# An attention kernel with a data-dependent list of key tiles: the skip of the general loop moved ahead of the last first-pair work, one optional pair fewer

### What is the reference?

```python
x = x + tanh(g_xattn) * xattn(layernorm(x), ctx, mask, ...)   # x (16, 56, 256), ctx (16, 1500, 256)
x = x + tanh(g_ffn) * ffn(layernorm(x), router, experts)      # 8 experts, top 2
# in xattn, 16 heads of 16:
scores = clip(q @ k.T / 4, -50, 50)
scores = where(attend, scores, -10000.0)
scores = clip(scores, -50.0, 50.0)          # a masked key weighs exp(-50), not 0
probs = softmax(scores)
delta = layernorm(clean(rs * clean(ctx_of(probs, v) @ Wo.T + bo)))
```

### What does the change do?

`NOPT` goes from 4 to 3, so that the list has 11 pairs (22 tiles) ahead of the general loop, not 12. On TensorE and VectorE the branch over the general loop stands ahead of the fourth first pair's p times v (`first_pv(3)`), and of its sums (`first_sums(3)`) and two context sums. On ScalarE three context sums that stood ahead of the general loop stand behind the exponentials of the three optional pairs, one behind each. Every index that is written as `NOPT + n` moves with it.

```diff
-NOPT = 4
+NOPT = 3
 LAST = NOPT + 7
 NLIST = LAST + 1
 NTAIL = NLIST + SURE
@@ tensor
             pe.wait_ge(counted, 1)
+            rest_pairs()
             first_pv(3)
-            rest_pairs()
             for i in range(NOPT):
                 early_pairs(i)
@@ scalar
-            sums_of(range(1, 6))
+            sums_of(range(1, 3))
 
             act_e.wait_ge(count_out, 1)
             act_e.wait_ge(counted, 1)
@@
             rest_exps()
             for i in range(NOPT):
                 early_exps(i)
+                sums_of([3 + i])
@@ vector
+            dve.wait_ge(counted, 1)
+            tiles = count_of(dve)
+            rest_pairs()
             first_sums(3)
             for n in range(2):
                 sum_all(*DVE_SUMS[n])
 
-            dve.wait_ge(counted, 1)
-            tiles = count_of(dve)
-            rest_pairs()
             for i in range(NOPT):
                 early_pairs(i)
```

### What did one profiled run look like?

One profiled execution on the slowest core, in us unless ns is written; L12 is line 12 of the kernel. 1 busy time (PEld: TensorE's weight loads), 2 busy tenths in 40 slices (PEclk: granted clock), 3 DMA queues, 4 the chain that ended last, 5 costly groups with the idle time before them and its releaser, 6 DMA issues.

```text
span 243.2 us, 7204 instructions
## 1 busy us (share of the span) xinstructions
PE 218.3 (90%) x2756; PEld 188.5 (78%) x2756; DVE 176.1 (72%) x456; ACT 146.3 (60%) x242; POOL 66.1 (27%) x138
## 2 busy tenths in 40 slices
PE   0689799539999999999999989899999989999993
PEld 0568688428888888888888868897699879899992
DVE  0788854971446899866877887979399989946754
ACT  1747667993555779969974797053645566324110
POOL 3372000020154442110000220163964987100000
PEclk9999999967999999999999999999999999999999
DMA  6999811157881289998899300021010000100101
GB/s 196 317 430 404 292 51 43 45 201 311 285 342 51 62 323 329 346 412 317 250 369 412 133 0 3 6 48 32 3 32 6 0 4 0 38 0 3 39 0 38
DMA packets 12867, 37.53 MB, mean 154 GB/s; under 512 B 2320, under 2 KB 10016, under 8 KB 10528
## 3 DMA queue, kind: packets, MB, share of 16 engines
q1 hardware_dynamic: 11728, 36.13, 41.7%
q10 hardware_dynamic: 1008, 0.92, 1.4%
q0 software_dynamic: 96, 0.00, 0.0%
HBM read 35.14 MB, written 0.92 MB: 148 GB/s over the span
## 4 chain that ended last, share of the span: by engine, by line
PE 65%; DVE 9%; ACT 7%; POOL 7%; issue 6%; DMA 3%; SPq 1%; DVEq 0%; ACTq 0%; POOLq 0%
PE bank L542 13%; PE bank L822 12%; PE bank L549 11%; PE bank L837 7%; PE bank L559 7%; POOL x_sb L518 6%; PE bank L570 6%; DMA x_sb<-x_dram 3%; ACT p L924 3%; PE bank L690 2%; PE bank L534 2%; PE bank L527 1%; ACT ctx_all L936 1%; DVE normed L1147 1%; ACT normed L943 1%
## 5 line engine op out<-in xcount | busy, mean ns | idle before, releaser
L924 ACT ACTIVATE p<-bank,mask_bias,mask_scale 125x896 f32<-125x896 f32 x38 | 39.8, 1097 | 25.5 <-PE bank L559 25.5
L822 PE MATMUL bank<-rowsT,gate_up 128*128 128x224 f32 x256 | 53.6, 354 | 0.0
L542 PE MATMUL bank<-ctx_pair,wk 128*128 128x250 f32 x152 | 40.5, 411 | 11.7 <-DMA ctx_pair<-ctx_dram 8.3
L822 PEld LDWEIGHTS bank<-rowsT,gate_up 128*128 128x128 f32 x256 | 48.0, 190 | 1.8 <-issue 0.3
L542 PEld LDWEIGHTS bank<-ctx_pair,wk 128*128 128x128 f32 x152 | 29.3, 203 | 17.0 <-issue 12.1
L549 PE MATMUL bank<-wv,ctx_pair 128*125 128x256 f32 x152 | 36.7, 384 | 0.0
L1178 DVE TENSOR_SCALAR p<-p 125x912 f32<-125x912 f32 x38 | 27.4, 737 | 11.9 <-ACT p L924 11.9
L837 PE MATMUL bank<-down,act 128*112 128x256 f32 x128 | 33.0, 383 | 0.8 <-DVE act L1478 0.6
L518 POOL TENSOR_TENSOR x_sb<-x_sb,p 112x128 f32<-112x128 f32 x64 | 31.2, 518 | 8.9 <-ACT p L1057 7.5
L1049 ACT ACTIVATE silu<-bank 128x224 f32<-128x224 f32 x32 | 11.4, 358 | 36.1 <-PE bank L822 36.1
L549 PEld LDWEIGHTS bank<-wv,ctx_pair 128*125 128x125 f32 x152 | 29.1, 192 | 4.5
(11 more groups left out here) (159 smaller groups left out, 284.8 us busy)
## 6 DMA issues: line engine op xcount, KB each, us to landing
ctx_all<-ctx_dram SPq DMA_DIRECT2D x13, 1500.0 KB, 8.5
ctx_pair<-ctx_dram SPq DMA_DIRECT2D x38, 125.0 KB, 5.2
gate_up<-ctx_dram SPq DMA_DIRECT2D x3, 1500.0 KB, 10.4
gate_up<-gate_up_dram SPq DMA_DIRECT2D x1, 2048.0 KB, 12.6
down<-down_dram SPq DMA_DIRECT2D x1, 1024.0 KB, 14.6
num<-acc SPq DMA_DIRECT2D x16, 57.0 KB
x_sb<-x_dram SPq DMA_DIRECT2D x2, 448.0 KB, 6.8
out_dram<-x_sb SPq DMA_DIRECT2D x4, 224.0 KB, 2.3
```

The lines of the kernel that those rows point to most:

```text
L542: mm = nc.tensor.matmul(bank[:, K_BANK, 2 * TT * m:2 * TT * (m + 1)], wk[:, k, P * m:P * (m + 1)], tile[:, :, k, :], start=(k == 0), stop= ...
L822: mm = nc.tensor.matmul(bank[:, GU_BANK[s], CHUNK * g:CHUNK * (g + 1)], gate_up[:, e, k, g, :], rowsT[:, k, CHUNK * c:CHUNK * (c + 1)], st ...
L924: nc.scalar.activation(p_tile[:, t].rearrange("t (j n) s -> t j n s", j=4)[:, :, :, 0:S], bank[0:TT, 0:4, DEN * t:DEN * (t + 1)].rearrange ...
```

### How long did it take before?

| what | before |
|---|---|
| time, median of 3 runs | 245.41 us (245.33 to 249.86) |
| time of the profiled execution | 245.03 us |
| its span | 243.2 us |
| TensorE matmul busy | 218.3 us, 90% |
| VectorE busy | 176.1 us, 72% |
| ScalarE busy | 146.3 us, 60% |
| share of TensorE in the chain that ended last | 65% |
| granted TensorE clock, 44 to 50 us | 1.00 |
| the same, 50 to 54 us | 0.61 |
| the same, 54 to 60 us | 0.69 |
| the same, 60 to 82 us | 1.00 |
| DMA share, 60 to 82 and 82 to 110 us | 0.54 and 0.88 |

### What was predicted before the run?

TensorE's own order was taken to bound the kernel where the change acts; 2.6 (hole) + 0.6 (clock) + 0.9 (useless p times v) - 1.0 (ScalarE) - 0.2 (streams) = 2.9 us less, giving 242.5 us, within 240.6 to 245.2.

### Faster or slower?

The edit saved 0.97% of the run time.

The kernel with the change takes 243.38 us (median of 20 executions) against 245.44 us for the kernel before (median of 20). The ratio of its time to before's is 0.9903, 95% interval [0.9874, 0.9933], that is 2.4 us less (0.0097 x 245.44), from 1.6 to 3.1.

The account below looks back on a forecast made before the run.

Parts of the forecast that it names:

- the hole: TensorE, 3.40 us of "issue" behind the fourth first pair's p times v: some 2.6 us expected back.
- the clock: First k projection, 3.67 us for a usual 1.89: shorter hole may keep clock up, worth up to 1.8, counted 0.6.
- ScalarE's wait: Behind the first optional pair, a context sum (1.45 us) and its read (0.19) before the k copy: about 1.0 us lost.
- two jumps of like price: Hole of 3.40 us on TensorE laid to jumps over the general loop and one absent optional pair; both go.
- The useless p times v of the absent pair: TensorE, absent optional pair: its p times v goes with 22 tiles or fewer, 0.93 us gained.
- the slack of 1.59 us: ScalarE's k copy ends at 68.95 us, is needed at 70.54; the sum was said to just fit.
- Nothing later gives it back: After the first stretch: no later loss of the 2.9 us gained, since pairs, sums and transfers move together.
- The strongest other side: Late sums hold SyncE, pair fetches land late, TensorE waits 2 us for several pairs; about 248 us (slower over 2%: 0.04).
- the 0.2 us counted for them: Context streams 5 to 7 released up to 8 us later by the sums, DMA queues half idle: 0.2 us lost.

### Why was the prediction right, and where its terms were off?

The prediction said 242.5 us, within 240.6 to 245.2, same within 2%. Measured: 243.38 us, by the ratio 2.4 us less where 2.9 was forecast. The direction and the main mechanism held; the terms for the hole, the clock and ScalarE's wait were mis-sized, and a later loss was missing.

**The main cause of the measured gain.** TensorE stood still for 3.40 us behind the last first pair's p times v while it jumped over a general loop that this input does not need; in the changed kernel it jumps in the 3.25 us in which it waits for VectorE anyway, and the k projection follows at once. With the branch moved alone, the stretch from that p times v to the first straight-line pair fell from 22.29 to 19.75 us and the time by 1.1% (ratio 0.9889, [0.9824, 0.9954]). With the shorter list alone the hole was still 1.92 us; the stretch fell to 20.07 us all the same and the time by 0.9% (0.9909 [0.9869, 0.9948]), by 0.82 us on the way from p times v to the k projection, 0.93 us of a p times v that is no longer done, and 0.47 us of better clock. By time, then, each half alone has about what both have together; it is the timeline that shows which of them closes the hole.

**The hole.** Forecast: 2.6 of 3.40 us back. In the whole change 3.14 us were back in one profile (0.26 us left) and all 3.40 in the other. The picture of two jumps of like price was wrong: the branch over the loop alone closes the hole with the absent pair's jump still in place. The Trainium skill, "Runtime: NRT & Kernel Launch", section "Instruction fetch mechanics", says that a taken branch to a target outside the window of pages that the instruction memory holds has to wait for a DMA fetch of that page. The traces agree by their times: the queue of the kind "instruction" of the kernel before moved 0.38 MB in 23 packets, 16.5 KB each (0.38 MB / 23), and one of them stands at each hole. Before, it started at 50.66 us, just behind p times v (which ended at 50.38), took 1.19 us, and TensorE went on at 53.79. With the shorter list alone it started at 49.87 and TensorE went on at 52.50, with the sums alone moved 52.37 and 55.37. With the branch moved alone it started at 47.96, and in the two profiles of the whole change at 49.37 and 47.39: each time inside the 3.25 us of waiting for VectorE, and no hole followed. This queue before, in the hole (50.38 to 53.79 us), and with the branch moved alone, in the wait for VectorE (46.32 to 49.57 us), as packets, MB, share of 16 engines:

```profile
q8 instruction: 1, 0.02, 2.2%
...
q8 instruction: 1, 0.02, 2.1%
```

So the hole ends 2.6 to 3.1 us behind the start of such a packet, and moving the branch moves the packet. Since "issue" names no cause, that TensorE waited for this fetch is still a reading of times, and what fills the 1.6 to 1.9 us from the packet's end to TensorE's next matmul is not shown.

**The clock.** Forecast: 0.6 us gained by a shorter hole. This is the step that failed: the shorter hole did not keep the clock up. Against their full-clock lengths (0.93, 1.89 and 1.73 us) the last first p times v and the first k and v projections lost 2.1 us before the change (1.06, 3.67 and 1.92 us). In the whole change they lost 2.75 us in one profile (1.89, 3.63, 1.78) and 1.8 us in the other (1.70, its stop of 0.26 left out, 2.91 and 1.73). The 3.25 us of waiting ahead of that p times v were left as they were, and a granted clock of 0.50 to 0.70 at 50 to 54 us followed them in both profiles; it was 0.50 there with the branch moved alone and with the sums left ahead too, where no hole stood either. The gain was +0.3 or -0.65 us.

**The useless p times v of the absent pair.** Forecast 0.93 us, and so it came: the kernel after has 1216 of these matmuls, not 1280, and the second pair goes without.

**ScalarE's sums.** Forecast: 1.0 us lost behind the first optional pair, nothing behind the others. The whole change shows a wait of 0.76 us for the k copy at the second pair in both profiles, and none at the third and the first straight-line pair. The forecast counted 1.45 + 0.19 = 1.64 us for a sum and its read, which is more than the slack of 1.59 us that it was said to fit; the read overlaps what follows, so a sum delays by 1.45 us, and 1.45 - (1.59 - 0.93) = 0.79 is what was measured but for 0.03. What was not asked is whether the sums had to move at all. They did not: with the whole change but the three sums left ahead, ScalarE came only 0.20 us late for the first scores, the 0.76 us went, and the same stretch took 18.83 and 18.81 us against 18.72 and 19.43. Moved alone in the kernel before, the sums made no difference (ratio 1.0015 [0.9985, 1.0045]). The whole change had 0.9903 [0.9874, 0.9933] in 20 executions and 0.9837 [0.9769, 0.9905] in four more. The change with the sums left ahead had 0.9777 [0.9708, 0.9847] beside those four, and 0.9842 [0.9788, 0.9896] in a later series. So this part brings nothing that can be seen here and may cost something: up to the expert stage the first profile with the sums left ahead is 0.25 and 0.97 us ahead of the two profiles of the whole change (93.87 us against 94.12 and 94.84). By the times it stays open, since the intervals overlap (0.9903 with 0.9842, 0.9837 with 0.9777).

**Nothing later gives it back.** So the forecast had it, and this was wrong by 0.7 us. The stretch of straight-line pairs took 74.70 us before and 75.40 and 75.41 us after, with a stop of 0.47 us after the 59th matmul of one p times v in both profiles. With the shorter list alone it was 74.88, with the branch moved alone 74.79, with the sums left ahead 75.04 us, none with that stop. But the same p times v took 1.20 us with the shorter list alone and 1.18 us with the sums left ahead, for 1.00 in the kernel before, and it is its 60th matmul that comes late there too. Timeline of TensorE with the shorter list alone (start us, us, instruction):

```profile
107.02 1.20 PE L570 MATMUL bank<-p,v 125*17 125x57 f32 x64
```

So the place of the stop comes with the shorter list, which costs 0.18 us there, and the late sums go with its greater length: 0.5 us more than the shorter list alone (75.40 - 74.88), 0.4 us more than with the sums left ahead (75.41 - 75.04), which has another 0.18 us in a k projection. An instruction packet stands ahead of it in each kernel. It started 0.80 and 0.85 us ahead of that p times v in the whole change and 1.4 to 1.5 us ahead of it in the kernels without the stop; what made it start later is not shown.

The sum by what was measured, for the second profile of the whole change: 3.40 (hole) - 0.65 (clock) + 0.93 (p times v) - 0.76 (wait for ScalarE) = 2.9 us in the first stretch (22.29 - 19.43), less 0.7 in the next, makes 2.2; for the first profile 3.57 - 0.70 = 2.9. The measured 2.4 lies between, but these sums leave out the last stretch, which was 1.2 to 1.5 us longer than before by falls of the clock at 145 us in one profile of the kernel and at 171 us in the other. With it, and with a fall at 17 us in the first, the spans are 243.5 and 241.9 us against 243.2 before.

**The strongest other side.** Forecast as a risk: late streams of context delay the pair fetches and TensorE waits 2 us for several pairs. The streams did come late (their fetches were issued by 62.7, 67.8 and 73.4 us, where they had been by 53.5, 61.7 and 62.1), but in no profile of the change did a pair of the list wait for its data, so nothing stands for the 0.2 us counted for them. The DMA share rose from 0.54 to 0.76 at 60 to 82 us instead. The risk was real, though: with the sums alone moved in the kernel before, TensorE waited 1.09 us at 84 us for a pair fetch that had been issued behind a late stream, for one pair and not for several, in the one profile taken.

### What carries over to other kernels?

Look for what a branch over a large block costs its engine even when the block is not entered; here TensorE stood still for 1.92 to 3.40 us behind it. Place such a branch where that engine waits for another anyway. Before you move work of a second engine "out of the way", look at what the first engine still has to do before it needs that engine: here the sums came 0.20 us late for it, and no more. A shorter hole need not bring the clock back: here another idle stretch of 3.25 us stood right ahead of it, and the granted clock was 0.50 to 0.70 behind it all the same.

### What did the runs show of the hardware?

- Skipping a loop that is not entered left TensorE without work for 1.92 us (shorter list alone), and with a second skip behind it for 2.56 us (sums alone moved) and 3.40 us (before). The share of DMA at 50 to 54 us was 0.82, 0.26 and 0.69, so the hole does not grow with it.
- TensorE stops in straight-line code too: 0.47 us ahead of the same 60th matmul in both profiles of the change, 0.26 and 0.31 us ahead of the 24th matmul of the last first p times v (first profile of the change, second with the sums left ahead), 0.43 us at 113 us and 1.78 us at 121 us in the latter, and 1.95 us at 126 us with the sums alone moved. Behind the 1.95 and the 1.78 us the granted clock fell to 0.72 (128 to 134 us) and 0.54 (122 to 128 us). Each of these stops ends 2.2 to 2.8 us behind the start of a packet of the queue of the kind "instruction". DMA ran at a share of 1.03 to 1.09 around the 0.47 us of the second profile, the 1.78 and the 1.95 us, but at 1.01 and 0.98 around the same 60th matmul in kernels without a stop (shorter list alone, sums left ahead), so that load alone does not make it. The Trainium skill, "Runtime: NRT & Kernel Launch", section "Instruction fetch mechanics", holds the fetch to be hidden by the pace at which instructions are issued. The packets' times speak for fetches that were not hidden in full here; no run separates that.
